# Row-normalisation stages of a two-layer transformer kernel: router weights loaded at another place, statistics in fewer operations, score transposes one tile later

### Which function is being tuned?

```python
x = _layernorm(x + _L0_attn_ref(x, Wq, Wk, Wv, Wo, bo), axis=-1)
# _L0_ffn_ref
scores = jnp.einsum('bsd,d->bs', hidden_states, w_router)
top_scores, top_idx = jax.lax.top_k(scores, k)          # k = S/2
...
x = _layernorm(x + _L0_ffn_ref(x, ...), axis=-1)
x = _layernorm(x + _L1_attn_ref(x, ...), axis=-1)
# _L1_ffn_ref
weights = (jnp.einsum('bsd,do->bso', x, w_r) + b_r).squeeze(-1)
threshold = jax.lax.top_k(weights, k)[0][:, -1]
...
x = _layernorm(x + _L1_ffn_ref(x, ...), axis=-1)
```

### What does the change do?

`WR` gets a place of its own. The first row is loaded at the start of the program, the second at the start of the mix stage, ahead of the loads of `X2R`. The rank tables `RTAB` of rows 1 are loaded after the eighth residual tile, and residual tiles 8 to 15 then wait for the mix stage's last product. The first four `W1A` blocks of layer 1 wait for the last residual tile. Per tile, VectorE's small operations go from nine to six, with the factor 1/D taken into ScalarE's Ln. The score transposes, their copies, the comparisons and the rank sums come one tile later. The ring `MX` has three buffers, not four, and the weights `KVR1` load with `KVR2` to `KVR7`.

```diff
--- before.py
+++ after.py
@@ -26,9 +26,9 @@
 NT = T // 128
 NSEL = T // 2
 NS = NSEL // 128
-ROW = D + 8
+ROW = D + 4
 NX = 5
-NMX = 4
+NMX = 3
 TABLES = 329
 
 
...
@@ -172,6 +172,10 @@
         self.XB = [self.XBA[:, c * T:(c + 1) * T] for c in range(NC)]
 
         with ExitStack() as a:
+            sb("pad2", [128, 108808 // 4], F32, a)
+            self.ROUTE = Mem()
+            self.ROUTE.WR = sb("WR", [128, D], F32, a)[:]
+        with ExitStack() as a:
             vthi = sb("VTHI", [128, 4 * 16 * 256], BF16, a)
             self.VT = [vtlo, vthi]
             self.VT4 = [v[:].rearrange("p (h t a d) -> p h t a d", h=4, t=16, a=4) for v in self.VT]
@@ -192,8 +196,7 @@
             self.CTX += [sb(f"CTX{c}", [128, T], BF16, a) for c in range(4, NC)]
 
         with ExitStack() as a:
-            m = self.ROUTE = Mem()
-            m.WR = sb("WR", [128, D], F32, a)[:]
+            m = self.ROUTE
             m.TWICE = [sb(f"TWICE{i}", [128, D], F32, a)[:] for i in range(2)]
             m.SROW = sb("SROWB", [128, T], F32, a)[:]
             m.CMP = [sb(f"CMP{i}", [128, T], BF16, a)[:] for i in range(2)]
@@ -204,11 +207,9 @@
             m.ZW = sb("stZW", [128, NT], F32, a)[:]
             m.SSQ = sb("stSSQ", [128, NT], F32, a)[:]
             m.M = sb("stM", [128, NT], F32, a)[:]
-            m.Q = sb("stQ", [128, NT], F32, a)[:]
             m.V = sb("stV", [128, NT], F32, a)[:]
             m.R = sb("stR", [128, NT], F32, a)[:]
             m.B = sb("stB", [128, NT], F32, a)[:]
-            m.T1 = sb("stT1", [128, NT], F32, a)[:]
             m.SC = self.ROWS[:, :, D]
             m.U = sb("stU", [128, NT], F32, a)[:]
             m.W = sb("stW", [128, NT], F32, a)[:]
@@ -261,7 +262,7 @@
                 m.KVR[c] = sb(f"KVR{c}", [128, 3 * 1024], BF16, a)[:]
             with ExitStack() as b:
                 m.OT = [sb(f"OT{i}", [128, NC * 512], BF16, b)[:] for i in range(2)]
-            for c in (2, 3, 0, 1):
+            for c in (2, 3, 1, 0):
                 m.KVR[c] = sb(f"KVR{c}", [128, 3 * 1024], BF16, a)[:]
             m.RWK = sb("RWK", [128, NC * T], BF16, a)[:]
 
@@ -582,7 +583,7 @@
     e.wait_ge(s.wo0_in, 16 * (n + 1))
     e.wait_ge(s.wo1_in, 16 * (n + 1))
     e.wait_ge(s.id_in, 16)
-    for it in range(NT + 4):
+    for it in range(NT + 5):
         t = it
         if t < NT:
             if n == 0 and t == 12:
@@ -598,14 +599,14 @@
                     mm = e.matmul(k.PAIR[t % 3][:, half * 512:half * 512 + 512], src,
                                   out[:, c * 512:c * 512 + 512], start=(c == 0), stop=(c == NC - 1))
             mm.then_inc(s.rw_mm, 1)
-        t = it - 2
+        t = it - 3
         if 0 <= t < NT:
             e.wait_ge(s.score, w + t + 1)
             if t >= 1:
                 e.wait_ge(s.row_ev, w + t)
             e.transpose(k.P[6][:, 0:128], m.SC[:, t:t + 1].to_broadcast([128, 128]),
                         k.IDF[:]).then_inc(s.row_mm, 1)
-        t = it - 4
+        t = it - 5
         if 1 <= t < NT:
             e.wait_ge(s.cmp_done, w + t + 1)
             if t >= 2:
@@ -638,7 +639,7 @@
         t = it - 1
         if 0 <= t < NT:
             e.wait_ge(s.st_w, w + t + 1)
-            a2 = ln.inc(e.activation(m.A2[:, t:t + 1], m.W[:, t:t + 1], AF.Ln, bias=k.EPSC[:, 1:2]))
+            a2 = ln.inc(e.activation(m.A2[:, t:t + 1], m.W[:, t:t + 1], AF.Ln, scale=1.0 / D, bias=k.EPSC[:, 1:2]))
             e.activation(k.ROWS[:, t, 0:D], k.ROWS[:, t, 0:D], AF.Identity, scale=m.R[:, t:t + 1],
                          bias=m.B[:, t:t + 1]).then_inc(s.x1_done, 1)
             e.wait_ge(s.act_ln, a2)
@@ -647,32 +648,42 @@
             e.wait_ge(s.x1_done, w + t + 1)
             if t >= 2 or n == 1:
                 e.wait_ge(s.x2a_out if t % 2 == 0 else s.x2b_out, 16 * (8 * n + t // 2))
+            if n == 1 and t == 0:
+                e.wait_ge(s.rwk, NU)
             e.activation(m.TWICE[t % 2], k.ROWS[:, t, 0:D], AF.Identity,
                          scale=m.A2[:, t:t + 1]).then_inc(s.x2_done, 1)
         t = it
         if t < NT:
             e.wait_ge(s.st_v, w + t + 1)
-            r = ln.inc(e.activation(m.R[:, t:t + 1], m.V[:, t:t + 1], AF.Ln, bias=k.EPSC[:, 0:1]))
+            r = ln.inc(e.activation(m.R[:, t:t + 1], m.V[:, t:t + 1], AF.Ln, scale=1.0 / D, bias=k.EPSC[:, 0:1]))
             e.wait_ge(s.act_ln, r)
             e.activation(m.R[:, t:t + 1], m.R[:, t:t + 1], AF.Exp, scale=-0.5).then_inc(s.r_exp, 1)
-        t = it - 2
+        t = it - 3
         if 0 <= t < NT:
             e.wait_ge(s.row_mm, w + t + 1)
+            if n == 1 and t == 0:
+                e.wait_ge(s.rwk, NU)
             e.activation(m.SROW[:, 128 * t:128 * t + 128], k.P[6][:, 0:128],
                          AF.Identity).then_inc(s.row_ev, 1)
+
+
+def rows_gpsimd(e, k, n):
+    if n == 1:
+        e.wait_ge(k.s.res3_in, 16 * RESIDUAL_TILES[3])
+        for g in range(4):
+            e.dma_start(out=k.W1A[g], in_=k.w1d[1][g]).then_inc(k.s[f"w1_{g}_in"], 16)
 
 
 def rows_vector(e, k, n):
     s, m = k.s, k.ROUTE
     w = NT * n
-    st = Tally(s.st, 5 * w)
+    st = Tally(s.st, 2 * w)
     rk = Tally(s.rank, 2 * n)
-    e.wait_ge(s.rt_in, 16 * (n + 1))
     e.wait_ge(s.wr_in, 16 * (n + 1))
     e.memset(m.GS, 0.0)
     e.tensor_reduce(m.SW, m.WR, axis=AX.X, op=ALU.add).then_inc(s.wr_sum, 1)
     e.wait_ge(s.wr_sum, n + 1)
-    for it in range(NT + 5):
+    for it in range(NT + 6):
         t = it
         if t < NT:
             e.wait_ge(s.rw_mm, w + t + 1)
@@ -686,35 +697,33 @@
                                    accum_out=m.SUM[:, t:t + 1]).then_inc(s.z_add, 1)
         t = it - 1
         if 0 <= t < NT:
+            c = slice(t, t + 1)
             e.wait_ge(s.r_exp, w + t + 1)
-            b = st.inc(e.scalar_tensor_tensor(m.B[:, t:t + 1], m.M[:, t:t + 1], -1.0, m.R[:, t:t + 1],
-                                              ALU.mult, ALU.mult))
-            u = st.inc(e.tensor_tensor(m.U[:, t:t + 1], m.V[:, t:t + 1], m.R[:, t:t + 1], ALU.mult))
-            e.wait_ge(s.st, b)
+            e.tensor_tensor(m.B[:, c], m.M[:, c], m.R[:, c], ALU.mult)
+            e.scalar_tensor_tensor(m.W[:, c], m.V[:, c], m.R[:, c], m.R[:, c], ALU.mult, ALU.mult).then_inc(s.st_w, 1)
+            e.wait_ge(s.st, 2 * (w + t) + 2)
             if n == 0:
-                t1 = st.inc(e.tensor_tensor(m.T1[:, t:t + 1], m.B[:, t:t + 1], m.SW, ALU.mult))
+                e.tensor_tensor(m.SC[:, c], m.U[:, c], m.R[:, c], ALU.mult).then_inc(s.score, 1)
             else:
-                t1 = st.inc(e.tensor_scalar(m.T1[:, t:t + 1], m.B[:, t:t + 1], m.SW, k.CP[:, 144:145],
-                                            ALU.mult, ALU.add))
-            e.wait_ge(s.st, u)
-            e.tensor_tensor(m.W[:, t:t + 1], m.U[:, t:t + 1], m.R[:, t:t + 1], ALU.mult).then_inc(s.st_w, 1)
-            e.wait_ge(s.st, t1)
-            e.scalar_tensor_tensor(m.SC[:, t:t + 1], m.ZW[:, t:t + 1], m.R[:, t:t + 1], m.T1[:, t:t + 1],
-                                   ALU.mult, ALU.add).then_inc(s.score, 1)
+                e.tensor_scalar(m.SC[:, c], m.U[:, c], m.R[:, c], k.CP[:, 144:145],
+                                ALU.mult, ALU.add).then_inc(s.score, 1)
         t = it
         if t < NT:
+            c = slice(t, t + 1)
             e.wait_ge(s.z_add, w + t + 1)
-            mean = st.inc(e.tensor_scalar(m.M[:, t:t + 1], m.SUM[:, t:t + 1], 1.0 / D, None, ALU.mult))
+            mean = st.inc(e.tensor_scalar(m.M[:, c], m.SUM[:, c], -1.0 / D, None, ALU.mult))
             e.scalar_tensor_tensor(m.JW, k.ROWS[:, t, 0:D], 1.0, m.WR, ALU.mult, ALU.mult,
-                                   accum_out=m.ZW[:, t:t + 1])
+                                   accum_out=m.ZW[:, c]).then_inc(s.z_w, 1)
             e.wait_ge(s.st, mean)
-            q = st.inc(e.tensor_tensor(m.Q[:, t:t + 1], m.M[:, t:t + 1], m.M[:, t:t + 1], ALU.mult))
             e.wait_ge(s.z_sq, w + t + 1)
-            e.wait_ge(s.st, q)
-            e.scalar_tensor_tensor(m.V[:, t:t + 1], m.SSQ[:, t:t + 1], 1.0 / D, m.Q[:, t:t + 1],
-                                   ALU.mult, ALU.subtract).then_inc(s.st_v, 1)
-        t = it - 3
+            e.scalar_tensor_tensor(m.V[:, c], m.SUM[:, c], m.M[:, c], m.SSQ[:, c],
+                                   ALU.mult, ALU.add).then_inc(s.st_v, 1)
+            e.wait_ge(s.z_w, w + t + 1)
+            st.inc(e.scalar_tensor_tensor(m.U[:, c], m.M[:, c], m.SW, m.ZW[:, c], ALU.mult, ALU.add))
+        t = it - 4
         if 0 <= t < NT:
+            if t == 0:
+                e.wait_ge(s.rt_in, 16 * (n + 1))
             e.wait_ge(s.row_ev, w + t + 1)
             if t >= 3:
                 e.wait_ge(s.col_mm, (NT - 1) * n + t - 2)
@@ -789,10 +798,7 @@
     s, m = k.s, k.ROUTE
     if n == 0:
         e.wait_ge(s.cx_out, (H // 2) * NTT)
-    else:
-        e.wait_ge(s.rwk, 4 * NC)
-    e.dma_start(out=k.RTAB[:], in_=k.rtd_).then_inc(s.rt_in, 16)
```

(25 more changed lines are left out.)

### Where does the old version spend its time?

The page is one execution under the profiler, slowest core; times in us unless marked ns, Lnnn a source line. Parts: engine busy times, 40 slices in busy tenths (PEclk is TensorE's granted clock), DMA queues, the critical chain, the costliest instruction groups (busy, mean ns, idle before and its releaser), DMA issues.

```text
span 1545.4 us, 19541 instructions; the slowest of 8 cores (1523.0 to 1545.4 us)
## 1 busy us (share of the span) xinstructions
PE 1241.1 (80%) x5937; PEld 515.6 (33%) x5937; DVE 699.1 (45%) x1396; ACT 797.3 (52%) x1257; POOL 182.7 (12%) x182
## 2 busy tenths in 40 slices
PE   3999788878888867299999839878764754999996
PEld 1433222222222223144444324334331322444442
DVE  0433532453433289610023248999994894000221
ACT  4357689867888778123312256666532870332212
POOL 1000300031000010210011021111221002100110
PEclk9999899989999999599999959999996985999998
DMA  9402100030003745598231185000168656990110
GB/s 151 63 14 66 31 14 1 15 123 1 15 1 50 154 170 204 188 206 154 43 89 49 41 209 141 5 1 1 69 139 190 246 199 164 187 164 0 56 55 41
DMA packets 41860, 143.25 MB, mean 93 GB/s; under 512 B 4129, under 2 KB 10913, under 8 KB 37152
## 3 DMA queue, kind: packets, MB, share of 16 engines
q0 software_dynamic: 24096, 79.83, 26.1%
q1 hardware_dynamic: 17664, 62.18, 10.9%
HBM read 154.44 MB, written 42.07 MB: 127 GB/s over the span
## 4 chain that ended last, share of the span: by engine, by line
PE 57%; DVE 17%; issue 11%; ACT 7%; DMA 5%; POOL 1%; DVEq 1%; ACTq 0%; SPq 0%; POOLq 0%
PE SL L929 11%; PE SL L916 9%; PE CX L374 8%; PE P L334 7%; PE SL L356 6%; PE CX L916 4%; PE P L340 4%; PE CX L929 4%; DVE AB L1234 3%; DVE EE L1237 3%; DVE AB L1232 2%; DVE XK L1212 2%; DMA WV<-Wvh 2%; PE SL L598 2%; ACT PBt L433 1%
## 5 line engine op out<-in xcount | busy, mean ns | idle before, releaser
L433 ACT ACTIVATE PBt<-SL 128x1024 bf16<-128x1024 f32 x200 | 169.0, 890 | 47.6 <-PE SL L356 45.5
L430 ACT ACTIVATE PBt<-SL,BSP 128x512 bf16<-128x512 f32 (+1 forms) x240 | 130.8, 622 | 93.7 <-PE SL L356 93.2
L334 PE MATMUL P<-XB,WQK 128*128 128x512 bf16 x512 | 161.2, 405 | 19.8 <-DMA XB<-xT 19.8
L929 PE MATMUL SL<-W2A,Hs 128*128 128x512 bf16 x768 | 166.7, 379 | 2.9 <-ACT Hs L1015 2.9
L356 PE MATMUL SL<-QK 64*128 64x512 bf16 (+3 forms) x640 | 118.2, 365 | 46.3 <-ACT PBt L433 28.1
L916 PE MATMUL SL<-XST,W1A 128*128 128x512 bf16 x640 | 141.4, 379 | 0.0
L1128 PE MATMUL SL<-XK,KVR 128*128 128x512 bf16 x512 | 127.5, 404 | 16.4 <-DVE XK L1212 15.4
L929 PEld LDWEIGHTS SL<-W2A,Hs 128*128 128x128 bf16 x768 | 75.0, 98 | 94.0 <-issue 3.9
L1020 ACT ACTIVATE JS<-XP 128x1024 bf16<-128x1024 f32 x16 | 16.9, 1057 | 169.7 <-DVE XP L991 169.7
L374 PE MATMUL CX<-PBt,VTHI 128*128 128x512 bf16 (+3 forms) x320 | 89.1, 362 | 12.9 <-DVE PBt L493 8.0
L1015 ACT ACTIVATE Hs<-SL,CP 128x1024 bf16<-128x1024 f32 x44 | 48.8, 1113 | 93.6 <-PE SL L916 93.6
(11 more groups left out here) (173 smaller groups left out, 1875.8 us busy)
## 6 DMA issues: line engine op xcount, KB each, us to landing
X<-ROWS SPq DMA_DIRECT2D x32, 516.0 KB, 2.7
W1A<-W1g POOLq DMA_DIRECT2D x16, 1024.0 KB, 10.6
W2A<-W2g POOLq DMA_DIRECT2D x16, 1024.0 KB, 15.1
X<-TWICE SPq DMA_DIRECT2D x16, 512.0 KB, 2.7
X2R<-X SPq DMA_DIRECT2D x16, 512.0 KB, 8.8
ROWS<-X SPq DMA_DIRECT2D x16, 512.0 KB, 8.6
y<-TWICE SPq DMA_DIRECT2D x16, 512.0 KB, 2.7
XB<-xT POOLq DMA_DIRECT2D x4, 1024.0 KB, 36.9
```

What stands on the lines that cost most here:

```text
L334: mm = e.matmul(out, k.WQK[:, w0:w0 + 128], k.XB[c][:, tt * 512:tt * 512 + 512], start=(c == 0), stop=(c == NC - 1))
L430: ac = e.activation(pb[:, i * 512 + lo:(i + 1) * 512], sl[:, i * 512 + lo:(i + 1) * 512], AF.Exp, scale=0.125, bias=k.BSP[:, b:b + 1])
L433: ac = e.activation(pb.rearrange("p (a b) -> p a b", a=2)[:, :, lo:512], sl.rearrange("p (a b) -> p a b", a=2)[:, :, lo:512], AF.Exp, scal ...
L929: mm = e.matmul(k.PAIR[i % 3][:, half * 512:half * 512 + 512], m.H[:, f * NSEL + i * 128:f * NSEL + i * 128 + 128], k.W2A[:, f * D + half ...
```

### How fast was the old version?

| | us |
|---|---|
| median of 3 runs (lowest to highest) | 1545.03 (1543.72 to 1546.87) |
| profiled execution, its own time | 1547.26 |
| its span, slowest core (core 0) | 1545.4 |
| spans of the other cores | 1523.0 to 1539.6 |
| rows 0: first residual sum to last rank sum, core 0 | 543.71 to 633.71 |
| rows 1: first residual sum, core 0 | 1185.66 |

### What was expected?

The prediction took both rows stages to begin idle, waiting for router weights on the path. Terms: 23.7 us gained from the waits, 2 inside the stages, 4.5 lost to loads and stalls: -21.2, so 1524 us, likely 1516 to 1531.

### Faster or slower?

The kernel now needs 1.2% more time.

The change made the kernel slower. The median went from 1545.4 us to 1564.4 us; the ratio is 1.0122, 95% interval [1.0107, 1.0137]. The forecast was 1524 us, faster. Some executions of every kernel here ran with one or both dies at a lower clock and are left out of the ratios, while medians of all executions contain them.

What follows compares the result with a forecast made beforehand.

Steps and rivals of the forecast that it cites:

- the two waits for the router weights: Ahead of rows 0 and rows 1: resident weights remove idle waits of 6.8 and 16.9 us, 23.7 together, all on the path.
- 2 us of stalls: Rows 1: residual tiles 8 to 15 and the W1A blocks, loading later among stores, cost 2 us.
- The prediction's own way to the other side: Rows 1: late loads hold up stores, 16 tiles lose 1.5 us each, 24 in all; 1548 us; no chance given.
- 1 us a stage: Inside both rows stages: fewer small VectorE operations and later turning, less one more comparison (2 us), gain 2 us in all.
- The second weights ahead of the `X2R` loads: Start of the mix stage: 0.5 MB of weights loaded ahead of the X2R loads it waits for costs 1.5 us.
- the first ones at the start: Program start: the first router weights join the loads there, where the chain waits too, costing 1 us.
- The smaller ring: Ring MX with three buffers, not four: should cost nothing.

### Why was the prediction wrong?

**The main cause.** The kernel became 19 us slower because in rows 1 its output stores now share the DMA engines with loads that used to run before the stage, and the engines are full. The wait for the router weights, 17 us before rows 1, was not empty: in it the four `W1A` blocks of the next feed-forward net were loading (issued 3 us into it, 10.5 to 29.0 us to landing, median 19.6), and the weights themselves waited behind them (13.5 us to landing, against 5.7 us at rows 0, where no `W1A` moved). The change let the stage start at once and put both these blocks and eight residual tiles among its stores. The stores of the output tiles then took 18.5 us to land instead of 2.7, and ScalarE, with two output buffers, waited 33.3 us for them. Rows 1 went from 78.0 to 106.2 us, mean of the cores: 28.2 us lost against 24.8 us of waits gained. With nothing but the `W1A` blocks moved behind the stores, rows 1 took 84.1 us and the wait was 6.4 to 9.3 us. So these blocks carry about 22 of the 28 us. The kernel as a whole fell only from 1564.4 to 1551.8 us, since the blocks then held up the end of the stage.

**Step by step.**

- The prediction took the two waits for the router weights, 6.8 and 16.9 us, as gained whole ("all of it on the path"). The waits did go (-7.6 and -17.2 us, mean). But the second was shared by a load that had to happen anyway. With only the order of the loads in rows 1 put back, the `W1A` blocks were issued at the same time as in the kernel before, and the stores, now 17 us earlier, ran into them: 17 to 21 us of waits. With the old order and the old addresses together, the kernel took 1546.2 us, the time of the kernel before. This step failed.
- For late residual tiles and `W1A` blocks among the stores of rows 1 it allowed "2 us of stalls". This term failed with it: rows 1 lost 28.2 us. The prediction's own way to the other side (24 us lost, 1548 us) named the mechanism, but lay outside its range, and it spread the loss as 1.5 us on each of 16 tiles, where the slowest core had four waits of up to 11.4 us. What was missing was a sum for the DMA engines. From 1165 to 1240 us the kernel before used 38.4% + 31.8%, or 53 us of 75 on all 16 engines, and some of it in the wait. To that the change added eight residual tiles of 0.5 MB, and took most of the wait away. It also left the engines idle (a share of 0.01, where it had been 0.83 to 1.01) for the ten microseconds before the mix stage's last product, in which those tiles had been loading; with the order and the addresses put back and `W1A` behind the stores, the share was about 0.5 in most of rows 1, no wait for the stores was left, and the kernel took 1542.1 us, with `W1A` now holding up the start of the next stage.
- Slower transfers were not foreseen at all. The rows of 4112 bytes and the places 32 bytes off made the same stores of rows 0 take 80.8% of the DMA engines, not 48.4%, and land in 5.5 us, not 2.7. Undoing only this gave 1562 us; doing only this to the kernel before cost 0.2% [0.0, 0.4]. It is a small part of the loss.
- Six small VectorE operations instead of nine, and a later turning of the scores, were to gain "1 us a stage". In rows 1 without stalls (order and addresses put back, `W1A` behind the stores) first to last residual sum took 76.4 us, a gain of 1.6. But the stretch from there to the last rank sum grew by 2.4 us in rows 0 and 2.1 us in rows 1: one more comparison, 2.3 us for the last tile, falls behind the last sum. The prediction had this comparison inside its 1 us, so in rows 1 the term came out as a loss of 0.5 us, not a gain of 1.
- In rows 0 the earlier start was half given back: +3.8 us from first to last residual sum. The trace shows two small VectorE operations at the second tile of 2.3 us each, where such operations take 0.2 us (VectorE's timeline of the kernel after):

```profile
538.62 2.32 DVE L719 SCALAR_TENSOR_TENSOR stV<-stSUM,stM,stSSQ 128x1 f32<-128x1 f32 x1
540.86 2.38 DVE L722 SCALAR_TENSOR_TENSOR stU<-stM,SW,stZW 128x1 f32<-128x1 f32 x1
```

  One or two such operations of 1.6 to 2.4 us, not always the same, stand near the start of rows 0 on every core of the kernel after and of its variants, and on no core of the kernel before, with the old or the new addresses. What makes them slow was not tested, nor that they are what rows 0 lost.
- The second weights ahead of the `X2R` loads ("1.5 us") and the first ones at the start ("1 us") cost 3.0 and 2.1 us. The smaller ring was to cost nothing, and the mix stage took 261.0 us in both kernels.

The Trainium skill, in Trainium Kernel Development and Optimization, section Key Constraints, says that DMAs issued from several queues run on the same 16 engines and interleave. The traces agree: with only the order of the loads put back, stores on SyncE's queue took 24.5 us to land, not 2.7, while GpSimd's queue moved `W1A`. The Trainium skill, in DMA: Bandwidth & Descriptors, section How a descriptor splits into AXI transactions, gives an example in which a descriptor that starts off a 256-byte boundary needs 25 beats of 32 bytes, not 18. Seven more beats on a row of 129 would be 5%, an estimate from that page. The measured 48.4 to 80.8% is far more, and here the measurement decides.

**What stays open.** Which of the two address changes slows the stores, the row length or the 32-byte places, was not separated. Nor was a place for `W1A` found that costs nothing: among the stores it cost 22 us, behind them 10 us. Whether a third output buffer would let ScalarE run past the late stores was not tried. The shares of order (12 us), addresses (3.6 us) and `W1A` (22 us) in the 28 us of rows 1 overlap and do not add up, as each was measured by undoing it alone.

### What carries over to other kernels?

Before a wait is counted as a gain, list what else moves during it: a load that lands under a wait is paid for by that wait, and must find another place when the wait goes. Add up the DMA time of a stage (share of the window times its length) as for any engine, and look at how many buffers stand between the stores and the engine that fills them. When bytes are cut from a tensor to make room, compare the addresses of everything behind it, and the landing time of a transfer that should not have changed.

### What did the hardware show that was not expected?

- In rows 0 a store of 128 rows of 4 KB took twice as long to land, 5.5 against 2.7 us, after row lengths went from 4128 to 4112 bytes and buffers moved from multiples of 64 to 32 bytes off. This appeared when the addresses alone were changed in the kernel before (6.0 to 6.3 us), and went when they alone were restored (2.6 to 2.8 us). Late in rows 1, from 1240 to 1280 us, where only stores move, it was less: 4.0 to 4.2 us, against 2.6 to 2.7 before.
- With the order of the loads alone put back, 0.5 MB stores issued 7 us and more behind four `W1A` loads on another queue took 24.5 us to land, about as long as those loads (24.0 us).
- Two VectorE operations on 128x1 values took 2.3 us each at the start of rows 0 on the slowest core of the kernel after, ten times their usual time, and one or two of 1.6 to 2.4 us on each of its other cores.
